# Attention of layer 0 as a pipeline over tiles, with 32x32 products set between wide products of other tiles

## The chip, the cores and the metric

One Trainium2 chip, one of its cores. The metric is device time in microseconds (us) of one execution, the median of three runs. Engines are named as in the profile: PE multiplies matrices (PEld is its weight load), DVE is the vector engine, ACT the scalar engine, POOL the general one, SP issues DMAs. Only PE writes products, into PSUM banks of 128 x 512 fp32; DVE and ACT read them out.

## The reference

Two layers over x (32 x 32 x 512, 1024 rows) and a context. Each has a cross-attention, a self-attention and a mixture of experts. The part that the change touches is the middle of layer 0: a causal self-attention of 16 heads, then a "latent" attention of 16 heads of width 16 whose output goes through a projection and a router.

```
x = x + _L0_attn_ref(_layernorm(x), qkv_weights)
    qkv = x @ W                      # 512 -> 3 * 512
    a = q k^T / sqrt(32), causal     # 32 x 32 per batch and head
    heads = softmax(a) @ v
x = x + _L0_ffn_ref(_layernorm(x), ...)
    Q, K, V = hs @ q_w + q_b, hs @ k_w + k_b, hs @ v_w + v_b
    ao = softmax(Q[..., :16] K^T / 4) @ V
    mla_out = ao @ o_w + o_b
    probs = softmax(mla_out @ router_w + router_b)
    ... experts on mla_out, chosen by probs (a later phase)
```

## The kernel before

The kernel runs six phases one after the other, with a barrier of all engines between them; `phase_self0` is the second, and the only one that changes. It holds x as T = 8 tiles of 128 rows (four batches of 32 rows each). For every tile it does nine steps: normalise and transpose (`x_T`), the three products Q, K, V (`qkv`), scores of 16 heads (`scores0`), the weighted sums (`sum0`), then the same again for the latent attention (`x_T`, `latent_qkv`, `scores1`, `sum1`) and the output product (`out`). A product of 128 x 512 is four steps in depth (two for `out`), written by `product` as plain fp32 matmuls. The heads are 32 x 32 matmuls: `heads` issues 64 of them for a tile and a step, four batches side by side in four quarters of the array. Each fp32 matmul, wide or small, has two records in the trace.

The order is written by `staggered`: tiles go in two groups of two, the second one step behind the first, and the loop `pe.Fori(0, T // SL)` runs twice over four tiles. So on PE a whole step of one group stands behind a whole step of the other: 24 wide products, then 256 small ones, and so on. Every engine works through its list in order; semaphores (`r_ready`, `r_free`, `at_ready`, `at_free`) say when a PSUM bank is written or read. When all tiles are through, `router_tensor`, `router_scalar` and `router_vector` transpose the eight tiles of output rows, multiply them by the router's weights and take the softmax; the phase of the experts starts behind that.

Of the kernel before, what the change touches and what calls it, by code (L numbers as in the profile page):

```python
# [18 lines left out]
F32 = mybir.dt.float32  # L19
F32R = mybir.dt.float32r  # L20
# [5 lines left out]
ds = bass.ds  # L26
# [12 lines left out]
E = 8  # L39
# [670 lines left out]
def phase_self0(nc, core):  # L710

    A, x, tab = core.A, core.x, core.tab
    with ExitStack() as ctx:
        sb = lambda name, shape, dt=F32: ctx.enter_context(nc.sbuf_tensor("s0_" + name, shape, dt))
        sem = semaphores(nc, ctx, "s0_")
        sems = lambda name: [sem(f"{name}{s}") for s in range(SL)]
        LC = 3 * LAT

        wqkv = sb("wqkv", [P, K, 3 * D])
        latw = sb("latw", [P, K, LC])
        latb = sb("latb", [P, LC])
        latow = sb("latow", [P, 2, D])
        latob = sb("latob", [P, D])
        rw = sb("rw", [P, K, E])
        rb = sb("rb", [P, E])
        slots = lambda name, shape: [sb(f"{name}{s}", shape) for s in range(SL)]
        stats, mv, veps, rstd = slots("stats", [P, 6]), slots("mv", [P, 2]), slots("veps", [P, 1]), slots("rstd", [P, 1])
        mhalf = sb("mhalf", [P, 1])  # L730
        xn, xT = slots("xn", [P, D]), slots("xT", [P, K, P])
        qT, kT, kn, vn = slots("qT", [P, H, 32]), slots("kT", [P, LAT]), slots("kn", [P, D]), slots("vn", [P, D])
        qpad = slots("qpad", [P, H, 32])
        sm, pT = slots("sm", [P, H, S]), slots("pT", [P, H, S])
        nm, rs, ri = slots("nm", [P, H]), slots("rs", [P, H]), slots("ri", [P, H])
        ao, aoT = slots("ao", [P, LAT]), slots("aoT", [P, 2, P])
        lg, lmax, lsum, linv = sb("lg", [P, T, E]), sb("lmax", [P, T]), sb("lsum", [P, T]), sb("linv", [P, T])

        R = [ctx.enter_context(nc.psum_tensor(f"s0_R{s}", [P, 512], F32)) for s in range(SL)]
        AT = ctx.enter_context(nc.psum_tensor("s0_AT", [P, SL, 512], F32))  # L740

        wqkv_in, weights_in = sem("wqkv_in"), sem("weights_in")
        WEIGHTS = 16 * 6
        mhalf_set, qpad_zero = sem("mhalf_set"), sem("qpad_zero")
        var_ready, rstd_ready, xn_ready = sems("var_ready"), sems("rstd_ready"), sems("xn_ready")
        r_ready = sems("r_ready")
        r_free = sems("r_free")
        qT_ready, xn_added = sems("qT_ready"), sems("xn_added")
        heads_begun = sem("heads_begun")
        at_ready, at_free = sems("at_ready"), sems("at_free")  # L750
        shifted, exp_done, pT_ready = sems("shifted"), sems("exp_done"), sems("pT_ready")
        ao_ready = sems("ao_ready")
        logits_made, lshift, lexp = sem("logits_made"), sem("lshift"), sem("lexp")
        rows_stored = sem("rows_stored")


        XT0, UQ, UK, UV, XT1, ULQK, ULV, UAO, UO = range(9)
        USES = 9

        SCORE0, PV0, SCORE1, PV1 = range(4)  # L760


        GROUPS = ((0, 1), (2, 3))
# [3 lines left out]
        def ready(eng, s, it, n):  # L767
            eng.wait_ge(r_ready[s], USES * it + n + 1)

        def at_made(eng, s, it, n):  # L770
            eng.wait_ge(at_ready[s], 4 * it + n + 1)

        @block.sync
        def _(sp):
            sp.dma_start(wqkv[:], A["wqkv"].rearrange("(k p) n -> p k n", p=P)).then_inc(wqkv_in, 16)
            for t, a in ((latw, "lat_w"), (latow, "lat_ow"), (rw, "rw0")):
                sp.dma_start(t[:], A[a].rearrange("(k p) n -> p k n", p=P)).then_inc(weights_in, 16)
            for t, a in ((latb, "lat_b"), (latob, "lat_ob"), (rb, "rb0")):
                sp.dma_start(t[:], A[a].partition_broadcast(P)).then_inc(weights_in, 16)
            for t in range(T):  # L780
                sp.wait_ge(r_free[t % SL], USES * (t // SL) + UO + 2)
                sp.dma_start(core.rows_out[P * t:P * t + P, :], core.rows[:, t, :]).then_inc(rows_stored, 16)
            sp.wait_ge(rows_stored, 16 * T)

        @block.gpsimd
        def _(pool):
            pool.memset(mhalf[:], -0.5).then_inc(mhalf_set, 1)
            pool.wait_ge(mhalf_set, 1)

            def rsqrt(k):  # L790
                def step(it, slots):
                    for s in slots:
                        pool.drain()
                        pool.wait_ge(var_ready[s], 2 * it + k + 1)
                        pool.tensor_tensor(rstd[s][:], veps[s][:], mhalf[:], ALU.pow).then_inc(rstd_ready[s], 1)
                return step

            def add_normed(it, slots):

                for s in slots:  # L800
                    pool.wait_ge(xn_ready[s], 2 * it + 2)
                    pool.tensor_tensor(x[:, ds(SL * it + s, 1), :].rearrange("p a d -> p (a d)"),
                                       x[:, ds(SL * it + s, 1), :].rearrange("p a d -> p (a d)"), xn[s][:], ALU.add).then_inc(xn_added[s], 1)
            for added in xn_added:
                pool.sem_inc(added, 1)
            with pool.Fori(0, T // SL) as it:
                staggered([rsqrt(0), None, None, rsqrt(1), add_normed, None, None, None, None], GROUPS, it)

        @block.vector
        def _(dve):  # L810
            def tile(it, s):
                return x[:, ds(SL * it + s, 1), :].rearrange("p a d -> p (a d)")

            def norm(it, slots, k):

                for s in slots:
                    dve.drain()
                    dve.bn_stats(stats[s][:], tile(it, s))
                for s in slots:
                    dve.drain()  # L820
                    dve.bn_aggr(mv[s][:], stats[s][:])
                for s in slots:
                    dve.drain()
                    dve.tensor_scalar(veps[s][:], mv[s][:, 1:2], EPS, None, ALU.add).then_inc(var_ready[s], 1)
                for s in slots:
                    dve.wait_ge(rstd_ready[s], 2 * it + k + 1)
                    if k == 0:
                        dve.wait_ge(xn_added[s], it + 1)
                    if k > 0:
                        ready(dve, s, it, XT0)  # L830
                    dve.tensor_scalar(xn[s][:], tile(it, s), mv[s][:, 0:1], rstd[s][:, 0:1],
                                      ALU.subtract, ALU.mult).then_inc(xn_ready[s], 1)

            def exps(it, slots, k):

                for s in slots:
                    dve.drain()
                    dve.wait_ge(exp_done[s], 2 * it + k + 1)
                    dve.transpose(pT[s][:].rearrange("p h q -> p (h q)"), sm[s][:].rearrange("p h q -> p (h q)")).then_inc(pT_ready[s], 1)
                    dve.tensor_reduce(rs[s][:], sm[s][:], X, ALU.add)  # L840
                for s in slots:
                    dve.drain()
                    dve.reciprocal(ri[s][:], rs[s][:])

            def norm0(it, slots):
                norm(it, slots, 0)

            def q_T(it, slots):
                for s in slots:
                    dve.drain()  # L850
                    ready(dve, s, it, UQ)
                    dve.transpose(qT[s][:].rearrange("p h q -> p (h q)"), R[s][:]).then_inc(r_free[s], 1)

            def softmax0(it, slots):
                for s in slots:
                    at_made(dve, s, it, SCORE0)
                    dve.scalar_tensor_tensor(sm[s][:], AT[:, s, :].rearrange("p (h k) -> p h k", h=H), float(DH) ** -0.5,
                                             tab("causal").unsqueeze(1).to_broadcast([P, H, S]), ALU.mult, ALU.min)\
                       .then_inc(at_free[s], 1)
                for s in slots:  # L860
                    dve.drain()
                    dve.tensor_reduce(nm[s][:], sm[s][:], X, ALU.max, negate=True)
                for s in slots:
                    dve.drain()
                    dve.tensor_tensor(sm[s][:], sm[s][:], nm[s][:].unsqueeze(2).to_broadcast([P, H, S]), ALU.add)\
                       .then_inc(shifted[s], 1)
                exps(it, slots, 0)

            def add_heads(it, slots):
                for s in slots:  # L870
                    dve.drain()
                    at_made(dve, s, it, PV0)
# [55 lines left out]
            for s in range(SL):  # L928
                last = dve.memset(qpad[s][:], 0.0)
# [1026 lines left out]
```

## Time and profile before

| | |
|---|---|
| runs | 2013.92, 2016.9, 2017.08 us, median 2016.9 |
| the profiled execution | 2019.07 us, its span (first to last instruction) 2017.2 us |
| PE busy | 1801.9 us (89%) |
| DVE, ACT, POOL busy | 937.1, 618.7, 500.2 us |
| the phase that changes | 570.41 to 871.13 us of the span, 300.72 us |
| PE busy in it | 234.73 us, granted clock 0.81 on the mean |

The phase begins with the issue of its first weight load and ends where the next phase's first instruction starts behind the barrier. What the change takes from or adds to this stretch is taken from or added to the time, since all engines meet at both ends of it. The granted clock is that of TensorE: 1.00 is 2.4 GHz, 0.50 is 1.2 GHz.

### The profile page before, as it was taken

How to read it: one execution, taken by the hardware profiler on the slowest of the kernel's cores; microseconds unless marked ns; L12 is line 12 of the kernel's file. 1: busy time of each engine (PE TensorE's matmuls, PEld its weight loads, DVE VectorE, ACT ScalarE, POOL GpSimd, SP SyncE). 2: the span in 40 equal slices, each digit the busy share in tenths (PEclk: the TensorE clock that was granted, in tenths of full speed). 3: DMA queues.
4: the chain of work that ended last, by engine and by line, in shares of the span. 5: the costliest groups of instructions: out<-in, count | busy, mean ns of one | idle time of the engine just before them, and what ended most of it. 6: DMA issues, size and time to landing. Idle time of an engine off the chain costs nothing. (4 is left out here: it accounts for less than half of the span.)

```text
span 2017.2 us, 38858 instructions
## 1 busy us (share of the span) xinstructions
PE 1801.9 (89%) x14860; PEld 1341.8 (67%) x14861; DVE 937.1 (46%) x1486; ACT 618.7 (31%) x1294; POOL 500.2 (25%) x394
## 2 busy tenths in 40 slices
PE   7999999999877787769999977678699999999996
PEld 5777777777634545458888842325588888888885
DVE  2444444444425534355547413635807483866800
ACT  2333333333211011015555521122133333333332
POOL 1211111111000001015555520000134443343432
PEclk9999999999977797769999977878699999999998
DMA  7211111010030000055656727350716364654612
GB/s 244 81 43 32 42 52 42 25 47 21 2 118 3 8 18 2 18 169 154 170 150 187 222 61 277 141 188 21 236 40 192 100 193 118 195 169 138 195 21 58
DMA packets 112036, 211.43 MB, mean 105 GB/s; under 512 B 8680, under 2 KB 29288, under 8 KB 111920
## 3 DMA queue, kind: packets, MB, share of 16 engines
q1 hardware_dynamic: 101648, 186.09, 27.2%
q0 software_dynamic: 10304, 24.12, 6.6%
q8 instruction: 65, 1.06, 0.2%
q14 instruction: 19, 0.16, 0.0%
HBM read 188.88 MB, written 23.40 MB: 105 GB/s over the span
## 5 line engine op out<-in xcount | busy, mean ns | idle before, releaser
L1356 POOL TENSOR_TENSOR x_hl<-rows,x_hh 128x512 fp32r<-128x512 f32 x138 | 189.7, 1375 | 266.2 <-ACT x_hh L1400 265.3
L1480 PE MATMUL x_YP<-x_w2l,x_hh 128*128 128x512 f32 x552 | 229.3, 415 | 4.7 <-DVE x_w2l L1309 4.1
L1458 PE MATMUL x_HP<-x_w1l,x_xh 128*128 128x512 f32 x552 | 221.5, 401 | 3.9 <-ACT x_xh L1379 3.9
L1307 DVE CAST x_w1h<-x_stage 128x1024 fp32r<-128x1024 f32 x96 | 111.4, 1160 | 231.7 <-PE x_HP L1463 230.1
L1481 PE MATMUL x_YP<-x_w2h,x_hh 128*128 128x512 f32 x552 | 217.6, 394 | 0.0
L1459 PE MATMUL x_HP<-x_w1h,x_xh 128*128 128x512 f32 x552 | 217.3, 394 | 0.0
L1385 ACT ACTIVATE rows<-x_HP 128x512 f32<-128x512 f32 x138 | 82.6, 599 | 371.4 <-PE x_HP L1463 371.4
L308 POOL TENSOR_TENSOR c_ctxl<-c_raw,c_ctxh 128x1024 fp32r<-128x1024 f32 x30 | 71.2, 2374 | 386.0 <-ACT c_ctxh L464 386.0
L1484 PE MATMUL x_YP<-x_w2h,x_hl 128*128 128x512 f32 x552 | 149.6, 393 | 0.0
L1463 PE MATMUL x_HP<-x_w1h,x_xl 128*128 128x512 f32 x552 | 149.6, 393 | 0.0
L1309 DVE TENSOR_TENSOR x_w2l<-x_stage,x_w2h 128x1024 fp32r<-128x1024 f32 x96 | 125.1, 1303 | 7.2
L486 ACT ACTIVATE c_sm<-c_sm,c_nmax 128x257 f32<-128x257 f32 x128 | 64.2, 503 | 207.3 <-DVE c_nmax L415 207.3
L1309 DVE TENSOR_TENSOR x_w1l<-x_stage,x_w1h 128x1024 fp32r<-128x1024 f32 x96 | 122.2, 1273 | 7.2
L1307 DVE CAST x_w2h<-x_stage 128x1024 fp32r<-128x1024 f32 x96 | 105.7, 1101 | 37.7 <-PE x_YP L1484 37.6
L1458 PEld LDWEIGHTS x_HP<-x_w1l,x_xh 128*128 128x128 f32 x552 | 104.8, 190 | 25.3 <-DVE x_w1l L1309 3.8
L1484 PEld LDWEIGHTS x_YP<-x_w2h,x_hl 128*128 128x128 f32 x552 | 104.2, 189 | 24.2
L1463 PEld LDWEIGHTS x_HP<-x_w1h,x_xl 128*128 128x128 f32 x552 | 104.7, 190 | 22.7
L1480 PEld LDWEIGHTS x_YP<-x_w2l,x_hh 128*128 128x128 f32 x552 | 104.5, 189 | 22.9 <-DVE x_w2l L1309 4.4
L103 PE MATMUL c_KV<-c_ctxl,c_wkh 128*128 128x512 f32 x256 | 107.9, 421 | 13.2 <-DVE c_ctxl L372 13.2
L1343 POOL TENSOR_TENSOR x_xl<-rows,x_xh 128x512 fp32r<-128x512 f32 x46 | 69.1, 1502 | 201.8 <-ACT x_xh L1379 201.8
L1459 PEld LDWEIGHTS x_HP<-x_w1h,x_xh 128*128 128x128 f32 x552 | 104.9, 190 | 20.7
L1481 PEld LDWEIGHTS x_YP<-x_w2h,x_hh 128*128 128x128 f32 x552 | 104.6, 190 | 18.4
(265 smaller groups left out, 3164.4 us busy)
## 6 DMA issues: line engine op xcount, KB each, us to landing
x_stage<-in_w SPq DMA_DIRECT2D x192, 512.0 KB, 4.2
l_ctxT<-in_ctxT SPq DMA_DIRECT2D x32, 516.0 KB, 7.8
c_raw<-in_ctxT SPq DMA_DIRECT2D x32, 512.0 KB, 3.8
l_ctxn<-in_ctx SPq DMA_DIRECT2D x32, 512.0 KB, 6.5
c_maskt<-in_mask SPq DMA_DIRECT2D x8, 514.0 KB, 4.4
rows_out<-rows SPq DMA_DIRECT2D x16, 256.0 KB, 2.0
sums<-x SPq DMA_DIRECT2D x2, 2048.0 KB, 12.7
s_wqkv<-in_wqkv SPq DMA_DIRECT2D x1, 3072.0 KB, 10.1
```

The lines of the kernel that those rows point to most:

```text
L103: pe.matmul(out, x_high, w_low, start=first, stop=False)
L308: pool.tensor_tensor(ctxl[:, slot, :, e, :], raw[:, r], ctxh[:, slot, :, e, :].bitcast(F32), ALU.subtract).then_inc(ctx_split, 1)
L1307: dve.tensor_copy(high, stage[:, q % RING])
L1309: dve.tensor_tensor(low, stage[:, q % RING], high.bitcast(F32), ALU.subtract).then_inc(split, 1)
L1356: pool.tensor_tensor(hl[:, 4 * c:4 * c + 4, :].rearrange("p k n -> p (k n)"), g[c % 2], hh[:, 4 * c:4 * c + 4, :].rearrange("p k n -> p (k ...
L1385: act.activation(h[c % 2], HP[:, c % 2, :], ACT.Copy).then_inc(h_copied, 1)
L1458: pe.matmul(HP[:, c % 2, :], xh[:, k, :], w1l[:, k, cols], start=(k == 0), stop=False)
L1459: pe.matmul(HP[:, c % 2, :], xh[:, k, :], w1h[:, k, cols], start=False, stop=False)
L1463: op = pe.matmul(HP[:, c % 2, :], xl[:, k, :], w1h[:, k, cols], start=False, stop=(k == K - 1))
L1480: pe.matmul(YP[:, 0, :], hh[:, k, :], w2l[:, k, :], start=(k == 0), stop=False)
L1481: pe.matmul(YP[:, 0, :], hh[:, k, :], w2h[:, k, :], start=False, stop=False)
L1484: op = pe.matmul(YP[:, 0, :], hl[:, k, :], w2h[:, k, :], start=False, stop=(k == NF - 1))
```

## The change

`phase_self0` is written anew; the shared helpers and the other phases stay. There are four parts.

1. **Three passes.** Each weight chunk (Q, K, V, LQK, LV, OUT) and each transposed activation is split into a rounded high part (an fp32r copy, by ACT) and a low part (the difference, by DVE or POOL). `project` multiplies high by low, high by high and low by high: three fp32r matmuls where one fp32 matmul stood. The splits of the weights are made once, at the start of the phase.
2. **Periods.** The loop over groups of tiles is gone. Program order goes through periods j = -1 to 11, written out in full. In period j PE works on Q, K, V and scores of tile j, on the sums and the latent products of tile j-1, on the latent sums and the output product of tile j-2, and on the router of tiles j-3 and j-4.
3. **Small between wide.** Behind every four small matmuls (one head of four batches) PE's list has one wide matmul of another tile's product, as long as there are any: 12 of Q beside the sums, 12 of V beside the latent sums, 12 of LQK beside the scores, 6 of OUT beside the latent scores. K and LV stand by themselves.
4. **Router tile by tile.** Transposes and router products are in the periods; only the softmax over all tiles is left for the end.

```diff
-            def product(s, it, n, lhs, rhs, w):
-                free(s, it, n)
-                for k in range(len(lhs)):
-                    op = pe.matmul(R[s][:, 0:w], lhs[k], rhs[k], start=(k == 0), stop=(k == len(lhs) - 1))
-                op.then_inc(r_ready[s], 1)
...
-            with pe.Fori(0, T // SL) as it:
-                staggered([x_T(0, XT0), qkv, scores0, sum0, x_T(1, XT1), latent_qkv, scores1, sum1, out], GROUPS, it)
...
-            router_tensor(pe, core, R, xT, rw, AT[:, 0, :], r_ready, r_free, USES * (T // SL), rows_made, logits_made)
...
+        PERIODS = range(-1, T + 4)
...
+            def low_chunk(c):
+                dve.wait_ge(chunk_high[c], 1)
+                dve.tensor_tensor(low[c][:], raw[c][:], high[c][:].bitcast(F32), ALU.subtract).then_inc(chunk_low[c], 1)
...
+            def high_chunk(c):
+                act.wait_ge(chunk_in[c], 16)
+                act.activation(high[c][:], raw[c][:], ACT.Copy).then_inc(chunk_high[c], 1)
...
+            def project(name, t, i, x_high, x_low, low_ready):
+
+                deep, out = DEEP[name], bank(name, t)[:, 0:WIDE[name]]
+                if i == 0:
+                    open_bank(name, t)
+                    if t == 0:
+                        pe.wait_ge(chunk_low[name], 1)
+                if i == 2 * deep:
+                    low_ready()
+                if i < 2 * deep:
+                    op = pe.matmul(out, x_high[:, i // 2, :], (low, high)[i % 2][name][:, i // 2, :], start=(i == 0), stop=False)
+                else:
+                    op = pe.matmul(out, x_low[:, i - 2 * deep, :], high[name][:, i - 2 * deep, :], start=False, stop=(i == 3 * deep - 1))
+                if i == 3 * deep - 1:
+                    op.then_inc(made[place[name, t][0]], 1)
...
+            def heads(out, w, h, lhs, rhs, done):
+
+                for b in range(NB):
+                    rows = slice(S * b, S * b + S)
+                    op = pe.matmul(out[rows, w * h:w * h + w], lhs[rows, h, :], rhs(rows), start=(h == 0), stop=(h == H - 1),
+                                   skip_group_check=True)
+                if h == H - 1:
+                    op.then_inc(done, 1)
...
+            for j in PERIODS:
                 for h in range(H):
...
+                    if is_tile(j - 1):
+                        sums(j - 1, h)
+                    if is_tile(j) and h < 3 * K:
+                        self_project("Q", j, h)
+                for i in range(3 * K):
+                    if is_tile(j):
+                        self_project("K", j, i)
+                for h in range(H):
+                    if is_tile(j - 2):
+                        latent_sums(j - 2, h)
+                    if is_tile(j) and h < 3 * K:
+                        self_project("V", j, h)
+                if is_tile(j - 1):
+                    pe.wait_ge(xn_ready[1], j)
+                    transposes("XT1", j - 1, xn[1], K)
+                for h in range(H):
+                    if is_tile(j):
+                        scores(j, h)
+                    if is_tile(j - 1) and h >= H - 3 * K:
+                        latent_project("LQK", j - 1, h - (H - 3 * K))
+                for i in range(3 * K):
+                    if is_tile(j - 1):
+                        latent_project("LV", j - 1, i)
+                if is_tile(j - 2):
+                    pe.wait_ge(ao_ready, j - 1)
+                    transposes("AOT", j - 2, ao, 2)
+                if is_tile(j + 1):
+                    pe.wait_ge(xn_ready[0], j + 2)
+                    transposes("XT0", j + 1, xn[0], K)
+                for h in range(H):
+                    if is_tile(j - 1):
+                        latent_scores(j - 1, h)
+                    if is_tile(j - 2) and 8 <= h < 14:
+                        out_project(j - 2, h - 8)
...
+                        pe.wait_ge(biases_in, BIASES)
+                    logits(j - 4)
+                if is_tile(j - 3):
+                    wait_read(pe, "OUT", j - 3)
+                    transposes("ROWST", j - 3, core.rows[:, j - 3, :], K)
```

On PE, the first loop over four tiles stood as follows before, in its middle (s_R and s_AT are PSUM banks, s_xT the transposed activations, s_qT, s_kn, s_pT, s_vn the heads' operands):

```order
L989 MATMUL s_R<-s_wqkv,s_xT 128x512 x24
L978 REGISTER_ALU
L994 REGISTER_ALU
L999 MATMUL s_AT<-s_vn,s_pT 32x32 x128
L999 MATMUL s_AT<-s_kn,s_qT 32x32 x128
L1006 REGISTER_ALU
L983 MATMUL s_R<-table,s_xn 128x128 x8
L999 MATMUL s_AT<-s_vn,s_pT 32x32 x128
L974 REGISTER_ALU
L989 MATMUL s_R<-s_latw,s_xT 128x512 x8
```

Wide and small products stood in blocks there. The start of a period in the changed kernel reads so on PE (s_PV and s_R are PSUM banks, s_lowQ and s_highQ the two parts of the Q weights):

```order
L1131 MATMUL s_R<-s_rw,s_rowsT 128x8 x4
L1054 MATMUL s_R<-table,rows 128x128 x4
L1092 MATMUL s_PV<-s_vn,s_pT 32x32 x4
L1067 MATMUL s_R<-s_lowQ,s_xh 128x512
L1092 MATMUL s_PV<-s_vn,s_pT 32x32 x4
L1067 MATMUL s_R<-s_highQ,s_xh 128x512
L1092 MATMUL s_PV<-s_vn,s_pT 32x32 x4
L1067 MATMUL s_R<-s_lowQ,s_xh 128x512
L1092 MATMUL s_PV<-s_vn,s_pT 32x32 x4
L1067 MATMUL s_R<-s_highQ,s_xh 128x512
```

Four small matmuls and one wide matmul now take turns, twelve times over. At the end of the phase PE's list before held all of the router in one block:

```order
L989 MATMUL s_R<-s_latow,s_aoT 128x512 x4
L1054 REGISTER_ALU
L1054 COMPARE_AND_BRANCH
L670 MATMUL s_R<-table,rows 128x128 x16
L675 MATMUL s_AT<-s_rw,s_xT 128x8 x16
L670 MATMUL s_R<-table,rows 128x128 x16
L675 MATMUL s_AT<-s_rw,s_xT 128x8 x16
```

The changed kernel's list ends with the last tile's chain, one step behind the other:

```order
L1092 MATMUL s_PV<-s_lvn,s_pT 32x16 x64
L1054 MATMUL s_R<-table,s_ao 128x128 x2
L1067 MATMUL s_R<-s_lowOUT,s_aoh 128x512
L1067 MATMUL s_R<-s_highOUT,s_aoh 128x512
L1067 MATMUL s_R<-s_lowOUT,s_aoh 128x512
L1067 MATMUL s_R<-s_highOUT,s_aoh 128x512
L1069 MATMUL s_R<-s_highOUT,s_aol 128x512 x2
L1131 MATMUL s_R<-s_rw,s_rowsT 128x8 x4
L1054 MATMUL s_R<-table,rows 128x128 x4
L1131 MATMUL s_R<-s_rw,s_rowsT 128x8 x4
```

Two of the eight tiles' transposes and three of their router products are still behind the last output product. On ACT, the first periods of the changed kernel have this order (s_raw, s_high: weights as loaded and their rounded copies; s_sm: the scores for the exponential):

```order
L1001 ACTIVATE s_xh<-s_R 128x512
L993 ACTIVATE s_highK<-s_rawK 128x2048
L993 ACTIVATE s_highV<-s_rawV 128x2048
L997 ACTIVATE s_kn<-s_R 128x512
L997 ACTIVATE s_vn<-s_R 128x512
L1001 ACTIVATE s_xh<-s_R 128x512
L993 ACTIVATE s_highLQK<-s_rawLQK 128x2048
L993 ACTIVATE s_highLV<-s_rawLV 128x1024
L993 ACTIVATE s_highOUT<-s_rawOUT 128x1024
L1009 ACTIVATE s_sm<-s_sm 128x512
```

Six weight copies are new on ACT, and three of them stand ahead of the first exponential.

## Rows read from the trace of the kernel before

**Rows 1.** The page: span, busy time of each engine.

```profile
span 2017.2 us, 38858 instructions
PE 1801.9 (89%) x14860; PEld 1341.8 (67%) x14861; DVE 937.1 (46%) x1486; ACT 618.7 (31%) x1294; POOL 500.2 (25%) x394
```

**Rows 2.** Stretches of the phase: length, engines' busy time (instructions), clock, DMA share, GB/s.

```profile
570.41:580.61 10.20, 1.97 (x8) 1.57 (x9) 5.09 (x12) 1.19 (x2) 1.20 (x3) 0.50 0.89 344
580.61:721.97 141.36, 111.06 (x2265) 65.47 (x2265) 60.91 (x120) 14.77 (x27) 10.19 (x12) 0.83 0.08 27
628.36:652.07 23.71, 12.05 (x778) 10.99 (x777) 13.72 (x25) 2.83 (x5) 3.85 (x4) 0.65 0.01 4
721.97:855.48 133.51, 109.11 (x2258) 63.92 (x2257) 57.07 (x111) 14.77 (x27) 9.11 (x10) 0.83 0.02 6
855.48:871.13 15.65, 12.60 (x97) 12.50 (x95) 2.00 (x7) 4.71 (x9) 0.00 (x0) 0.77 0.09 35
570.41:871.13 300.72, 234.73 (x4624) 143.46 (x4624) 125.07 (x250) 35.45 (x65) 20.50 (x25) 0.81 0.08 29
```

**Rows 3.** PE's timeline, plain fp32 products (two records each) and a transpose of two tiles.

```profile
614.43 14.00 PE L989 MATMUL s_R<-s_wqkv,s_xT 128*128 128x512 f32 x32 [0.98 <-DVE s_qT L852]
664.29 1.04 PE L983 MATMUL s_R<-table,s_xn 128*128 128x128 f32 x8
857.23 3.83 PE L675 MATMUL s_AT<-s_rw,s_xT 128*128 128x8 f32 x32
```

**Rows 4.** Timeline of PE in an earlier phase: three-pass wide products around sixteen small.

```profile
48.35 0.39 PE L104 MATMUL c_KV<-c_ctxh,c_wkl 128*128 128x512 f32 x1
48.58 0.40 PE L105 MATMUL c_KV<-c_ctxh,c_wkh 128*128 128x512 f32 x1
48.90 0.66 PE L546 MATMUL c_SC<-c_kT,c_qT 32*32 32x257 f32 x16
49.50 0.50 PE L103 MATMUL c_KV<-c_ctxl,c_wkh 128*128 128x512 f32 x1
49.84 0.40 PE L104 MATMUL c_KV<-c_ctxh,c_wkl 128*128 128x512 f32 x1
```

**Rows 5.** Timeline of PE, small products at both clocks: start, length, instructions, idle before.

```profile
603.97 2.42 PE L999 MATMUL s_AT<-s_kn,s_qT 32*32 32x32 f32 x256
606.32 1.98 PE L989 MATMUL s_R<-s_wqkv,s_xT 128*128 128x512 f32 x4
...
628.36 2.19 PE L999 MATMUL s_AT<-s_vn,s_pT 32*32 32x32 f32 x217
632.47 0.54 PE L999 MATMUL s_AT<-s_vn,s_pT 32*32 32x32 f32 x39 [1.91 <-issue]
632.86 0.94 PE L999 MATMUL s_AT<-s_kn,s_qT 32*32 32x32 f32 x88
636.73 1.93 PE L999 MATMUL s_AT<-s_kn,s_qT 32*32 32x32 f32 x128 [2.93 <-issue]
641.07 0.76 PE L999 MATMUL s_AT<-s_kn,s_qT 32*32 32x32 f32 x40 [2.40 <-issue]
```

**Rows 6.** Waits in the phase: who waited, us in total, times, longest.

```profile
PE s_AT L999 <- issue: 42.6, 21, 2.9
```

**Rows 7.** Groups by line, 603.97 to 606.2: count, busy us, mean ns of one.

```profile
L999 PE MATMUL s_AT<-s_kn,s_qT 32*32 32x32 f32 x256 | 2.4, 193 | 0.0
```

**Rows 8.** The same stretch, the weight loads (PEld).

```profile
48.35 0.19 PEld L105 LDWEIGHTS c_KV<-c_ctxh,c_wkh 128*128 128x128 f32 x1
48.90 0.18 PEld L546 LDWEIGHTS c_SC<-c_kT,c_qT 32*32 32x32 f32 x16 [0.36 <-issue]
49.49 0.19 PEld L103 LDWEIGHTS c_KV<-c_ctxl,c_wkh 128*128 128x128 f32 x1 [0.41 <-issue]
49.60 0.19 PEld L104 LDWEIGHTS c_KV<-c_ctxh,c_wkl 128*128 128x128 f32 x1
```

**Rows 9.** DMA issues: size, time to landing.

```profile
rows<-in_wk SPq DMA_DIRECT2D x1, 1024.0 KB, 5.7
```

**Rows 10.** Groups by line: work like that of the weight splits; then the softmax's steps.

```profile
L467 ACT ACTIVATE c_wkh<-rows 128x2048 fp32r<-128x2048 f32 x1 | 1.9, 1910 | 4.5 <-DMA rows<-in_wk 4.5
L369 DVE TENSOR_TENSOR c_wkl<-rows,c_wkh 128x2048 fp32r<-128x2048 f32 x1 | 2.3, 2293 | 8.3 <-ACT c_wkh L467 8.3
L857 DVE SCALAR_TENSOR_TENSOR s_sm<-s_AT,table 128x512 f32<-128x512 f32 x8 | 5.5, 690 | 24.5 <-PE s_AT L999 24.5
L839 DVE STREAM_TRANSPOSE s_pT<-s_sm 128x512 f32<-128x512 f32 x16 | 11.4, 711 | 1.7 <-issue 0.7
```

**Rows 11.** PE's timeline in the last phase, three-pass products where the clock is 0.50.

```profile
897.36 0.63 PE L1459 MATMUL x_HP<-x_w1h,x_xh 128*128 128x512 f32 x1
897.78 0.63 PE L1458 MATMUL x_HP<-x_w1l,x_xh 128*128 128x512 f32 x1
```

**Rows 12.** Timeline of DVE and POOL at the end of the phase.

```profile
868.12 0.22 DVE L697 TENSOR_TENSOR s_lg<-s_AT,s_rb 128x64 f32<-128x64 f32 x1 [11.66 <-PE s_AT L675]
...
871.13 0.18 POOL L1323 MEMSET x_scan<- 128x104 f32 x1 [70.43 <-POOLq L90]
```

More of the change, by code:

```diff
@@ L749, in phase_self0 @@
[L749 to L763, printed above, removed]
+        wide = lambda a, k: a.rearrange("p (k n) -> p k n", k=k)
@@ new lines, in phase_self0 @@
+        CHUNKS = ("Q", "K", "V", "LQK", "LV", "OUT")
+        DEEP = {c: K for c in CHUNKS} | {"OUT": 2}
+        WIDE = {c: D for c in CHUNKS} | {"LV": LAT}
+        raw = {c: sb("raw" + c, [P, DEEP[c], WIDE[c]]) for c in CHUNKS}
+        high = {c: sb("high" + c, [P, DEEP[c], WIDE[c]], F32R) for c in CHUNKS}
+        low = {c: sb("low" + c, [P, DEEP[c], WIDE[c]], F32R) for c in CHUNKS}
+        latb, latob = sb("latb", [P, LC]), sb("latob", [P, D])
+        rw, rb = sb("rw", [P, K, E]), sb("rb", [P, E])
@@ L798, in add_normed, with rsqrt @@
[L798 to L807, printed above, removed]
+            def rsqrt(n, t):
+                pool.wait_ge(var_ready[n], t + 1)
+                pool.tensor_tensor(rstd[n][:], veps[n][:], mhalf[:], ALU.pow).then_inc(rstd_ready[n], 1)
@@ new lines, in low_chunk @@
+            def low_chunk(c):
+                pool.wait_ge(chunk_high[c], 1)
+                pool.tensor_tensor(low[c][:], raw[c][:], high[c][:].bitcast(F32), ALU.subtract).then_inc(chunk_low[c], 1)
+            for j in PERIODS:
+                if is_tile(j - 1):
+                    rsqrt(1, j - 1)
+                    pool.wait_ge(xn_ready[1], j)
+                    pool.tensor_tensor(x[:, j - 1, :], x[:, j - 1, :], xn[1][:], ALU.add).then_inc(x_added, 1)
+                if is_tile(j + 1):
+                    rsqrt(0, j + 1)
+                if j == 0:
+                    for c in ("LQK", "LV", "OUT"):
+                        low_chunk(c)
@@ L848, in q_T @@
[L848 to L867, printed above, removed]
@@ new lines, in _ @@
+            for j in PERIODS:
+                if is_tile(j):
+                    if j == 0:
+                        high_chunk("V")
+                    copy("K", j, kn[:])
+                    copy("V", j, vn[:])
+                if is_tile(j - 1):
+                    high_x(1, j - 1)
+                if is_tile(j - 2):
+                    high_ao(j - 2)
+                if j == -1:
+                    high_chunk("Q")
+                if is_tile(j + 1):
+                    high_x(0, j + 1)
+                if j == -1:
+                    high_chunk("K")
+                if j == 0:
+                    for c in ("LQK", "LV", "OUT"):
+                        high_chunk(c)
+                if is_tile(j):
+                    exps(0, j, 1.0)
+                if is_tile(j - 1):
+                    exps(1, j - 1, float(KPH) ** -0.5)
+                if is_tile(j - 3):
+                    rows_T(j - 3)
@@ new lines, in latent_sums, with logits @@
+            def latent_sums(t, h):
+                if h == 0:
+                    wait_read(pe, "LV", t)
+                    pe.wait_ge(pT_ready[1], t + 1)
+                    pe.wait_ge(heads_read, min(t + 2, T))
+                heads(PV, KPH, h, pT[1], lambda rows: lvn[rows, KPH * h:KPH * h + KPH], pv_made[1])
+            def logits(t):
+                open_bank("LG", t)
+                wait_read(pe, "ROWST", t)
+                for k in range(K):
+                    op = pe.matmul(bank("LG", t)[:, 0:E], rowsT[:, k, :], rw[:, k, :], start=(k == 0), stop=(k == K - 1))
+                op.then_inc(made[place["LG", t][0]], 1)
```

471 lines of the change are left out of this document (251 added, 220 removed).

## The prediction

> **What bounds the kernel now.** I read the page first: PE is busy 89% of the span, every other engine under half [rows 1], so PE's time or PE's waiting sets the end. Then the changed phase in stretches [rows 2]: 10.20 us until the first wide product can start, 141.36 and 133.51 us for the two passes over four tiles, 15.65 us of router and softmax, together 300.72 us. In the passes PE is busy 111 and 109 us, at a mean clock of 0.83, and DVE, the next one, is busy 125.07 us of the whole phase, 15.6 per tile. A tile costs 34.4 us in the passes ((141.36 + 133.51) / 8) and 36.3 with its share of the router. PE decides, and loses in three places.
>
> First, plain fp32: 32 records take 14.00 us at full clock [rows 3], 0.43 each without the tail of the last, so a step of two records is 0.86 us. A three-pass step is three matmuls of 0.23 us (48.35 to 48.58, [rows 4]), 0.69 us. A tile has 18 steps of 512 columns and 4 of 256: 17.1 us against 13.8.
>
> Second, gaps inside the small products. In 628.36 to 641.83 PE stands idle 1.91, 2.93 and 2.40 us in the middle of a series, with no releaser, after 217, 127 and 128 records [rows 5]. In the phase such gaps ahead of small products come to 42.6 us in 21 places [rows 6], 5.3 us per tile; a few stand at a series' start and may hide a wait.
>
> Third, the clock: 0.83 in the passes, and 0.65 where the small products stand (628.36 to 652.07, [rows 2]).
>
> **What the change does to a tile.** The three passes take 3.3 us off the wide work of a tile. The gaps should go, because small products no longer come in long series. Set against this is the price of the new order: in 42 places per tile (12 Q, 12 V, 12 LQK, 6 OUT) PE changes from four small matmuls to one wide one and back.
>
> The earlier phase shows both changes [rows 4]. A wide matmul after a wide one starts 0.23 us later. The small ones start 0.32 us after the last wide one (48.58 to 48.90): 0.09 more. The first wide matmul after small ones starts 0.07 us before the recorded end of the last small one (48.90 + 0.66 = 49.56 against 49.50; in the changed phase 606.39 against 606.32, [rows 5]), and its successor follows 0.34 us later instead of 0.23: 0.11 more. The weight loads show why [rows 8]: between wide matmuls the next load starts with the matmul before it (48.35, 48.35), after small ones it starts only when these are through (49.49).
>
> One embedded step at full clock is therefore: wide matmul recorded for 0.50 us, the small ones start 0.07 before its end, 0.43; eight records of small matmuls, 8.7 ns apart ((2.42 - 0.19) / 255, with 0.19 for a single one, [rows 5, 7]) and 0.19 for the last, less 0.07, 0.18. Together 0.61, and I take 0.62. Apart from each other the same work would cost 0.23 + 0.07 = 0.30. So 42 steps cost 26.0 us, of which 13.4 are changing over.
>
> Two rules of the Trainium skill stand against each other here. "TensorEngine Tiling", Key Properties, says that a change of tiling mode drains the engine; the rows above agree and give the price. "TensorE: Matmul & The Clock Gate", Part 2, says that the engine's reorder window pulls weight loads ahead of matmuls that are still running; here that holds from wide to wide and not from small to wide. By the first a step is 0.62 us, by the second near 0.30.
>
> The rest of a period at full clock: 22 heads without a partner at 0.07, 1.5; K, 12 x 0.23 and its two changes, 3.0; LV, 12 of half width, which no row shows: between 0.11 (half of 0.23) and 0.23, I take 0.115, since plain fp32 halves too, 1.4; 14 transposes at 0.13 (1.04 / 8, [rows 3]), 1.8; the router's four products, 32 records for four tiles in 3.83 us, 0.96; eight more changes, 0.8; PE's wait for ACT between the second transpose and LQK (copy of V, then the high part, 0.6 each), 0.5. **A full period is 36.0 us**, 35.0 before the router joins in. DVE has its 15.6 plus two low parts of 0.69 and some waits, 18 us: it stays hidden, and so do ACT and POOL. In the steady state the change gains next to nothing: 36.0 against 36.3.
>
> **The ends.** Now only one tile is in front, so chains lie open.
>
> To the first wide product: 1 MB lands in 5.7 us [rows 9], ACT rounds it in 1.91 and DVE subtracts in 2.29 [rows 10]: 10.2 with the semaphores, as before (3 MB, 10.20).
>
> Period 0: Q at the slow clock, 12 x 0.43 ([rows 11]), 5.2; K 2.7; a wait for V's low part, which DVE makes behind the query transpose and a variance, 1.7; V 2.7; scores 1.2; then PE has nothing until the first softmax is through, 7.0, because ACT rounds LQK, LV and OUT (1.91 + 2 x 1.05, the latter half of a 128x2048 copy and its fixed part) ahead of the first exponential, and DVE's transpose of 0.71 follows. 20.5.
>
> Period 1: two embedded stretches fewer (no latent sums, no output), but the chains of the latent queries and of the softmax (three DVE steps of 0.69, exponential, transpose, [rows 10]) are open: 7.7 + 2.9 + 2.7 + 1.5 + 7.8 + 1.9 + 1.8, and 3.7 of waits, 30.
>
> Periods 2 and 3 at 35.0, 4 to 7 at 36.0: 214.
>
> Drain, from period 8: sums alone 2.6; heads, variance, rsqrt and normalisation on DVE and POOL 3.4; transpose and high part 1.3; LQK and LV at the slow clock 7; latent queries 2.5; latent scores with OUT 5 to 6; router 1.5: 24. Then the last latent softmax, sums, output product 10; last router products 4; softmax and barrier 3 (868.12 to 871.13 in the old phase, [rows 12]). 41.
>
> 10.2 + 20.5 + 30 + 214 + 41 = 315.7 us, against 300.72: **15 us slower, with the clock up.**
>
> **The clock.** Where a step runs at 0.50, wide matmuls are 0.42 apart [rows 11], the two changes cost about twice 0.20, and eight small records about 0.15 (40 in 0.76, [rows 5]): about 0.98 against 0.62. There are 282 embedded steps in all (7 x 12 Q, 6 x 12 V, 7 x 12 LQK, 7 x 6 OUT). None slow: nothing. All slow: 102 us. The old passes, with blocks of small products and gaps, have 0.83, a third of the time slow; the earlier phase of [rows 4], which alternates too, in longer series, runs at full clock; the gaps will be gone. I take a sixth, 47 steps, 17 us.
>
> Sum: 2019.07 + 15 + 17 = 2051 for a profiled execution; that one was 2.2 us above the median, so **2049 us**.
>
> **The rivals.**
> *The changes are cheap* (weight loads of the next kind pulled ahead when series are short). For it: matmuls of one kind do overlap, and no row shows just four small ones between single wide ones. Against it: in every row, small to wide waits for the end. With 0.30 a step the phase is 90 us shorter: 2049 - 90 = 1959, and with half of that 2004. It turns from slower to faster where a step, the clock included, drops, from a mean of 0.68 with the slow sixth, below 0.57 us (282 x 0.11 = 32). Chance 0.24. The reorder window of the Trainium skill's "TensorE: Matmul & The Clock Gate", Part 2, would make this case.
> *The clock stays low in the embedded stretches.* For it: wide matmuls fill only 0.23 of the 0.62 us there, and where the small products of the old phase stand the clock was 0.65 on the mean. Against it: K and LV are dense in each period. 2049 + 85 = 2134 at most, 2090 with half. Chance 0.18.
> *The gaps stay* (whatever makes them goes by the count of instructions, which hardly falls): 42.6 us, 2092. Against it: the first 217 records after a wide block came without one, and a period spreads its 512 records over 36 us, where the starved series got 128 in 4.3. Chance 0.04.
> *Nothing to tell*: a mean step of 0.55 to 0.58, or ends that are 32 us shorter than I hold. Chance 0.05.
>
> **How the numbers follow.** My forecast, slower at mostly full clock, has 0.49, with a range of its own of 2028 to 2080. Slower: 0.49 + 0.18 + 0.04 = 0.71; within 0.2% (4 us, about what a measurement tells from no change) 0.05; faster 0.24. The range for 8 in 10 leaves out the full saving (under 1970) and a clock that is low nearly throughout (over 2115): 1970 to 2115.
>
> **What would show it.** In the changed profile the phase should be some 330 us long. In the embedded stretches, wide matmuls should start 0.62 us apart at clock 1.00; K's 0.23 apart. PE should be idle some 7 us before the first sums, and gaps without a releaser should be found only where small products stand alone. If the embedded ones start 0.3 to 0.5 us apart, the price of changing is wrong and the kernel is faster; if they start 0.9 or more apart with PEclk at 0.50, the clock decides.

## The result and the profile after

The change makes the kernel slower: 2051.35 us (median of 4 runs, 2046.16 to 2063.6) against 2016.99 us for the kernel before on the same chip (4 runs, 2013.92 to 2024.0). The ratio is 1.0181, with a 95% interval of 1.0149 to 1.0214. The forecast was 2049. The execution that was profiled is the longest of the four, 2063.6 us, 12 us above the median; how much of these 12 us lies in the phase below is not measured.

The page of the changed kernel answers [rows 1]: PE is busy 77.5 us longer in a span that is 44.6 us longer.

```profile
span 2061.8 us, 39067 instructions
PE 1879.4 (91%) x15036; PEld 1400.6 (68%) x15037; DVE 952.1 (46%) x1516; ACT 628.2 (30%) x1300; POOL 510.3 (25%) x398
```

The changed phase by stretches answers [rows 2]: up to the first wide product, then period 0, periods 1, 2 and 3 (each from the first sums of one tile to those of the next), periods 4 to 7 together, the drain, and last the whole phase.

```profile
571.79:581.15 9.36, 0.95 (x4) 0.57 (x5) 4.01 (x6) 3.73 (x3) 1.10 (x3) 0.65 0.90 328
581.15:600.79 19.64, 12.33 (x168) 9.50 (x169) 10.78 (x14) 8.48 (x9) 5.75 (x2) 0.85 0.40 146
600.79:634.56 33.77, 30.70 (x452) 19.47 (x453) 11.94 (x26) 2.91 (x5) 8.31 (x6) 0.78 0.01 2
634.56:681.33 46.77, 46.77 (x589) 27.88 (x593) 16.14 (x34) 3.92 (x7) 2.38 (x3) 0.64 0.01 2
681.33:715.84 34.51, 34.29 (x609) 21.01 (x601) 16.54 (x34) 4.04 (x7) 2.37 (x3) 1.00 0.03 10
715.84:871.38 155.54, 154.44 (x2398) 95.02 (x2397) 63.55 (x132) 17.36 (x31) 8.95 (x11) 0.88 0.03 9
871.38:912.72 41.34, 29.93 (x601) 23.96 (x600) 15.61 (x39) 5.04 (x10) 1.82 (x2) 0.67 0.06 21
571.79:912.72 340.93, 309.40 (x4800) 197.42 (x4800) 138.56 (x280) 45.48 (x71) 30.68 (x29) 0.81 0.07 25
```

PE's time decides more than before: it is busy 309.40 us of 340.93, where it was 234.73 of 300.72. The clean reading of the new order is period 3: 34.51 us at clock 1.00, PE busy for 34.29 of it. Period 2 does nearly the same work (the router's transposes join in only behind it) in 46.77 us at clock 0.64. In PE's timeline the embedded steps of the two periods stand as follows, first at clock 0.50, then at 1.00:

```profile
636.96 0.80 PE L1067 MATMUL s_R<-s_highQ,s_xh 128*128 128x512 f32 x1
637.68 0.33 PE L1092 MATMUL s_PV<-s_vn,s_pT 32*32 32x32 f32 x8
637.94 0.80 PE L1067 MATMUL s_R<-s_lowQ,s_xh 128*128 128x512 f32 x1
...
682.12 0.50 PE L1067 MATMUL s_R<-s_highQ,s_xh 128*128 128x512 f32 x1
682.55 0.26 PE L1092 MATMUL s_PV<-s_vn,s_pT 32*32 32x32 f32 x8
682.75 0.51 PE L1067 MATMUL s_R<-s_lowQ,s_xh 128*128 128x512 f32 x1
```

From wide to wide it is 0.98 us at the low clock (637.94 - 636.96) and 0.63 at the high one (682.75 - 682.12). An embedded step is one wide product with the four small matmuls behind it. Of the 261 places where four small matmuls stand between two wide products (six of them between K and V), 55 began at clock 0.50. PE's weight loads in that place show where the time lies:

```profile
681.93 0.15 PEld L1092 LDWEIGHTS s_PV<-s_vn,s_pT 32*32 32x32 f32 x8 [0.24 <-issue]
682.12 0.19 PEld L1067 LDWEIGHTS s_R<-s_highQ,s_xh 128*128 128x128 f32 x1
682.55 0.15 PEld L1092 LDWEIGHTS s_PV<-s_vn,s_pT 32*32 32x32 f32 x8 [0.24 <-issue]
682.75 0.19 PEld L1067 LDWEIGHTS s_R<-s_lowQ,s_xh 128*128 128x128 f32 x1
```

No load of the other kind starts early: the small ones begin 0.43 us after the wide load (682.55 - 682.12), together with their products, and the wide one (682.75) only when the small loads are through (682.55 + 0.15).

The waits of PE in the phase, against [rows 6]:

```profile
PE s_PV L1092 <- DVE s_pT L915: 8.2, 2, 5.7
...
PE s_R L1067 <- DVE s_lowQ L860: 5.8, 1, 5.8
...
PE s_PV L1092 <- issue: 1.8, 2, 1.6
```

The gaps without a releaser fell from 42.6 us in 21 places to 1.8 in 2. Both of these stand in the drain, where small products stand alone; none stands between embedded steps:

```profile
875.85 1.04 PE L1092 MATMUL s_PV<-s_lvn,s_pT 32*32 32x16 f32 x62 [0.22 <-issue]
...
894.85 1.54 PE L1092 MATMUL s_PV<-s_lvn,s_pT 32*32 32x16 f32 x128 [1.56 <-issue]
```

### The profile page after: what moved, and what is told of

Read it like the earlier page. It is cut to its first block and busy times, and to the rows that moved or that the text cites. A ratio compares the mean times of both kernels' runs of the same rounds, so it can differ in the third digit from the quotient of the medians.

```text
span 2061.8 us, 39067 instructions
## 1 busy us (share of the span) xinstructions
PE 1879.4 (91%) x15036; PEld 1400.6 (68%) x15037; DVE 952.1 (46%) x1516; ACT 628.2 (30%) x1300; POOL 510.3 (25%) x398
```

## The experiments

Each was run against the kernel before on the same chip; e1 to e3 ran on one chip, e4 to e7 on a second, e8 to e11 on a third, so medians are best compared within one of these groups, and ratios across them. "From the first wide product" is the length from there to the end of the phase in the trace, and the clock is PE's mean over it; for the kernel before it is 290.52 us (141.36 + 133.51 + 15.65, [rows 2]).

| run | median us | ratio, 95% interval | from the first wide product, us | clock |
|---|---|---|---|---|
| the change | 2051.35 | 1.0181 [1.0149, 1.0214] | 331.57 | 0.82 |
| e1, Q's wide products in halves | 2113.91 | 1.0457 [1.0416, 1.0499] | 385.58 | 0.76 |
| e2, groups of four heads | 1969.4 | 0.9746 [0.9718, 0.9773] | 237.93 | 0.92 |
| e3, blocks of sixteen heads | 1947.31 | 0.9649 [0.9618, 0.968] | 220.81 | 0.91 |
| e9, the same again | 1949.29 | 0.9657 [0.9634, 0.968] | 218.80 | 0.92 |
| e8, the change with plain fp32 | 1996.09 | 0.9885 [0.9859, 0.9911] | 273.68 | 0.91 |
| e5, blocks with plain fp32 | 1962.54 | 0.9686 [0.9653, 0.972] | 243.10 | 0.90 |
| e11, the same again | 1961.69 | 0.9721 [0.9695, 0.9746] | 239.46 | 0.91 |
| e4, blocks, first exponential earlier | 1949.22 | 0.9628 [0.9603, 0.9653] | 217.47 | 0.92 |
| e10, the same again | 1950.45 | 0.9655 [0.963, 0.9679] | 217.71 | 0.93 |
| e6, blocks, Q first | 1950.51 | 0.9645 [0.9629, 0.9662] | 218.00 | 0.94 |
| e7, blocks, Q first, exponential earlier | 1953.8 | 0.966 [0.9632, 0.9687] | 224.39 | 0.91 |

My theory: each place where PE goes from four small products to a wide one and back costs 0.32 us at full clock, and the low clock adds to it. The rival: the phase is long because of its open chains at both ends and in its dependences, and the number of changes matters little. Counted in the traces of the phase, PE goes from a small matmul to a wide one (products, transposes and router together) 304 times in the changed kernel, 388 times in e1, 97 in e2, 30 in the blocks of sixteen, with three passes or plain, and 116 in e8. The expectations below count the embedded products alone, which leaves out the small matmuls that stand behind the last of them.

### More changes of kind, the same products (e1)

```
                 for h in range(H):
-                    if is_tile(j - 1):
-                        sums(j - 1, h)
-                    if is_tile(j) and h < 3 * K:
-                        self_project("Q", j, h)
+                    for half in range(2):
+                        if is_tile(j - 1):
+                            sums(j - 1, h, range(2 * half, 2 * half + 2))
+                        if is_tile(j) and h < 3 * K:
+                            self_project("Q", j, h, (half,))
```

> The twelve wide matmuls of Q that stand between small ones are cut into two halves of 256 columns, and each head's four small matmuls into two pairs, so the same products change between wide and small twice as often, in 7 x 12 = 84 places. Theory (each change from small to wide and back costs about 0.32 us whatever the work between): 84 x 0.32 = 27 us more than the changed kernel, about 2078 us, and in the trace the starts of half-wide matmuls in Q's stretch 0.47 us apart at full clock. Rival one (changes are cheap, the ends of the pipeline cost the time): no more than 5 us more. Rival two (the low clock is what costs): the same 0.6 us per head where the clock is 1.00, and more stretches at 0.50.

Measured: 62.6 us more than the change by the medians (2113.91 - 2051.35), 36 above the 2078 of the theory; by the two ratios it is 56, give or take 11, and by the two traces 54.0 (385.58 - 331.57). PE's timeline of e1 in period 1:

```profile
600.80 0.32 PE L1097 MATMUL s_PV<-s_vn,s_pT 32*32 32x32 f32 x4
601.04 0.58 PE L1068 MATMUL s_R<-s_lowQ,s_xh 128*128 128x256 f32 x1
601.56 0.32 PE L1097 MATMUL s_PV<-s_vn,s_pT 32*32 32x32 f32 x4
601.80 0.58 PE L1068 MATMUL s_R<-s_highQ,s_xh 128*128 128x256 f32 x1
```

Here a half step takes 0.76 us (601.80 - 601.04), at clock 0.50. The 20 half steps at clock 1.00 took 0.494 (median), where half of a whole step is 0.31: an added change costs 2 x 0.494 - 0.627 = 0.36, and 84 of them 30 us. That refutes rival two's unchanged 0.6 us per head (two half steps are 0.99), and rival one's 5 us in all. Of the 54.0 us in the traces 24 are left, and they go with the clock: 135 of 161 half steps began at 0.50, and the mean is 0.76 against 0.82. So the price was right, but the theory had put the clock at nothing, and here it fell as the order was broken up further. It doesn't follow the number of changes all the way: e2 with 97 stands at 0.92, e3 with 30 at 0.91.

### Fewer changes (e2, e3)

```
+            def together(small, small_t, wide, wide_t, count, first=0):
+
+                groups = [h for h in range(H) if h % 4 == 4 - 1 and h >= first]
+                for h in range(H):
+                    if is_tile(small_t):
+                        small(small_t, h)
+                    if h in groups and is_tile(wide_t):
+                        n = groups.index(h)
+                        for i in range(count * n // len(groups), count * (n + 1) // len(groups)):
+                            wide(wide_t, i)
...
-                for h in range(H):
-                    if is_tile(j - 1):
-                        sums(j - 1, h)
-                    if is_tile(j) and h < 3 * K:
-                        self_project("Q", j, h)
+                together(sums, j - 1, lambda t, i: self_project("Q", t, i), j, 3 * K)
```

(and so for the other three stretches; e3 has 16 in place of 4, so that all small products of a stretch stand ahead of all its wide ones).

> Four heads (16 small matmuls) stand together, then three wide ones. Places of change fall from 282 to 94. Theory: 188 x 0.32 = 60 us less than the changed kernel, and 10 less where fewer steps run at the low clock: about 1981 us, faster than the kernel before. Rival one (the ends of the pipeline): within 10 us of 2051. Rival two (gaps without a releaser return as soon as small products stand together): a gap of about 2 us per stretch, 28 stretches, 55 us given back, about 2036.

> All 16 heads of a step (64 small matmuls), then all its wide ones: about 28 places of change are left. Theory without gaps: 254 x 0.32 = 81 us less than the changed kernel, and the low clock mostly gone: about 1960 us. Theory with gaps: a series of 128 records is as long as those that were followed by gaps in the old kernel, so some of them return; with 1 us per series in 32 series 1990 us. Rival (the ends of the pipeline): within 10 us of 2051.

Measured: 1969.4 and 1947.31 us, both below the theory (1981; 1960 without gaps). With 97 places of change where there were 304 the time is 82 us less than the change, with 30 it is 104 us less (by the ratios 88 and 107). That is 0.40 us per place taken away in the first step (82 / 207) and 0.33 (22.1 / 67) in the second. Part of the first is the clock, 0.92 against 0.82; in the second the clock is nearly the same (0.92 and 0.91), so the price is read from it. PE's timeline of e3 in a full period:

```profile
647.06 1.31 PE L1092 MATMUL s_PV<-s_vn,s_pT 32*32 32x32 f32 x128 [0.53 <-issue]
648.30 0.50 PE L1067 MATMUL s_R<-s_lowQ,s_xh 128*128 128x512 f32 x1
648.64 0.40 PE L1067 MATMUL s_R<-s_highQ,s_xh 128*128 128x512 f32 x1
648.87 0.39 PE L1067 MATMUL s_R<-s_lowQ,s_xh 128*128 128x512 f32 x1
...
654.01 1.14 PE L1092 MATMUL s_PV<-s_lvn,s_pT 32*32 32x16 f32 x115
656.04 0.30 PE L1092 MATMUL s_PV<-s_lvn,s_pT 32*32 32x16 f32 x13 [0.89 <-issue]
```

The wide products stand 0.34 and then 0.23 us apart, as in [rows 4], and sums and Q together take 4.1 us (647.06 to 651.16, where K begins) in place of the 7.87 that they take in period 3 of the changed kernel (681.33 to 689.20). The gaps of the kernel before come back only a little, with series of 128 records where there were 256 and more. From the waits of e3:

```profile
PE s_PV L1092 <- DVE s_pT L915: 8.2, 2, 5.7
...
PE s_PV L1092 <- issue: 5.2, 5, 1.9
```

The open wait for the first softmax is the same 5.7 us as in the changed kernel. The rival falls: with the same waits at its start, and a drain that is only 5 us shorter (36.2 against 41.3), the stretch from the first wide product on is 111 us shorter.

### The embedding without the three passes (e8)

```
-                    op = pe.matmul(out, x_high[:, i // 2, :], (low, high)[i % 2][name][:, i // 2, :], start=(i == 0), stop=False)
...
+                op = pe.matmul(out, x_high[:, i, :], raw[name][:, i, :], start=(i == 0), stop=(i == deep - 1))
...
-                    if is_tile(j) and h < 3 * K:
+                    if is_tile(wide_t) and first <= h < first + count:
```

> The changed kernel's embedding, one wide product after each head's four small ones, with plain fp32 wide products: the change without its three passes. A projection is then 4 wide products where it was 12, so 14 are embedded per tile where there were 42. No weight is split. Theory (each change of kind and back costs 0.32 us at full clock): a period loses 28 x 0.32 = 9.0 us and gains 3.3 us of longer wide products, 5.7 us less, 45 for eight tiles; the fill gives 8 more; and the clock, which the embedded steps had low for 55 of 261 steps (some 18 us), gives half of that: 2051 - 45 - 8 - 9 = 1989, about the middle between 1975 and 2000, so faster than before (2017), which the change with its three passes is not. Rival (the change loses by its order and its open ends, not by the number of changes): the longer products are added to it, 2051 + 26 - 8 = 2069.

Measured: 1996.09 us, 7 above the theory and 73 below the rival. In PE's timeline one wide product is now two records, 0.43 us apart:

```profile
693.71 1.13 PE L1039 MATMUL s_R<-s_rawV,s_xh 128*128 128x512 f32 x2
694.76 0.25 PE L1056 MATMUL s_PV<-s_lvn,s_pT 32*32 32x16 f32 x8
694.94 1.12 PE L1039 MATMUL s_R<-s_rawV,s_xh 128*128 128x512 f32 x2
```

A step is 1.23 us (694.94 - 693.71; the median is 1.25 beside Q, LQK and OUT) against 0.86 + 0.07 apart from each other: 0.30 to 0.32 for the change and back, the same price. But a tile pays it 14 times and not 42 times. So the new order with plain products is 1.15% faster than the kernel before, although its products are embedded and not because of it: the same plain products in blocks (e11 below, on the same chip) take 1961.69 us, 34 less. The traces of these two differ by as much (273.68 - 239.46), at the same clock (0.91), with 116 places of change against 30. Some 4 of the 34 us are gaps without a releaser, which come to 8.9 us in e8:

```profile
PE s_PV L1056 <- issue: 4.5, 3, 2.6
PE s_SC L1056 <- issue: 4.4, 3, 1.6
```

The other 30 are 0.35 us per place. With the three passes, which turn each product into three instructions and so into three places, embedding costs 104 us against the blocks (e3; 107 by the ratios), and that makes the kernel slower than before.

### The three passes without the embedding (e5, e11)

e5 and its repeat e11 are the blocks of sixteen with the plain products of e8.

> The blocks of sixteen with plain fp32 wide products in place of the three passes, as in the kernel before: no weight is split, no low part is made, ScalarE copies the transposed tiles as they are. Theory: a step is 0.86 us against 0.69, 3.3 us per tile and 26 for the phase; the fill is shorter, since nothing waits for a weight's high and low part (about 4.2 us ahead of Q and some 4 ahead of the first sums), 8. Sum: 1947 + 26 - 8 = about 1965, and still faster than before, because the order and the missing gaps carry most of the gain. Rival 1 (the split of the products carries the gain, as the wide work is longer and denser): 1985 or more. Rival 2 (a denser PE keeps the clock up, so the longer products cost little): 1950.

> The blocks of sixteen with plain fp32 wide products again. Its trace has the wide products 0.88 us per step against 0.69, and the phase ends 18.6 us later than with three passes, as forecast (18); its median was 7 us above that of the blocks of sixteen, after the shift between the two chips. Theory: 18 us above the blocks of sixteen on the same chip (a ratio of 0.974). Rival (a busier PE keeps a higher clock, and part of it comes back): 7 us above (0.9685).

Measured on one chip: 12.4 us above the blocks of sixteen (1961.69 against 1949.29), between the theory's 18 and the rival's 7; the first pair, on two chips, gave 7 by the ratios (0.9686 against 0.9649). PE's timeline of e11:

```profile
581.69 3.60 PE L1039 MATMUL s_R<-s_rawK,s_xh 128*128 128x512 f32 x8
585.12 3.60 PE L1039 MATMUL s_R<-s_rawV,s_xh 128*128 128x512 f32 x8
...
647.47 3.70 PE L1039 MATMUL s_R<-s_rawQ,s_xh 128*128 128x512 f32 x8
651.01 3.60 PE L1039 MATMUL s_R<-s_rawK,s_xh 128*128 128x512 f32 x8
```

Four steps between wide products alone take 3.43 us (585.12 - 581.69), 0.86 each, as forecast for e5; the 0.88 of the second forecast (3.54 / 4, 651.01 - 647.47) has the change behind the sums in it. The phase ends 16.9 us later than in e9 (815.17 against 798.30). By the two intervals the difference is 13 us, give or take 7, which leaves the theory in and the rival at its edge; the clock is the same in both (0.91, 0.92), which speaks against the rival. So the three passes are worth some 13 us here, and the order alone, with plain products, 58 (2019.28 - 1961.69). What of the 58 belongs to the periods, to the router tile by tile and to the gaps was not taken apart; the gaps alone fall from 42.6 to 4.8 us (e11).

### The open ends (e4, e6, e7, e10)

e4: ACT takes the first exponential ahead of three weight copies. e6: a period begins with Q, the sums come behind it, and K and V stand together ahead of the latent sums. e7: both.

```
+                if is_tile(j):
+                    exps(0, j, 1.0)
                 if j == 0:
                     for c in ("LQK", "LV", "OUT"):
                         high_chunk(c)
-                if is_tile(j):
-                    exps(0, j, 1.0)
```

> The blocks of sixteen as before (1947.3 us), and ScalarE in period 0 takes the first exponential ahead of its high parts of LQK, LV and OUT. Products and data are the same. Theory (the fill is an open chain, and those three copies, 1.9 + 2 x 1.05 us, stand in it): PE's wait ahead of the first sums goes from 5.7 us to about 2, and the time falls by 3.5 us, to about 1944, if LQK's high and low parts are still there when period 1 asks for them (13 us later; each is made in 2 to 5 us). Rival (the wait only moves to LQK's low part, which GpSimd makes after the high part): no change, 1947, and a new wait of 3 to 4 us at LQK of period 1.

> Blocks without any embedding on the side of the first softmax: in a period PE does the projection Q first, then the sums of the last tile's softmax, then K, V, the latent sums, and the rest as in the blocks of sixteen. So Q of the next tile covers the wait for the last softmax. Products and data are the same; the changes between wide and small products become fewer by some 5 per period. Theory: the wait ahead of the sums (5.7 us in period 0, about 1 to 2 in each later period of the blocks of sixteen) is filled with Q's 2.8 us, and each removed change gives 0.32 us: 5 to 12 us less than 1947, about 1939. Rival (other chains end last in a period: heads, variance and transposes before LQK become late because the sums now start 2.8 us later): no change or up to 10 us slower, with the wait at LQK or at the second transpose.

> Both together: Q first, and the first exponential ahead of the high parts of LQK, LV and OUT. If the two cover the same wait in period 0 (Q of period 1 fills 2.8 of 5.7 us), the second one still gives about 2 us: about 1937. If they add up, 1935. If Q first is the wrong order, the same as the blocks of sixteen with the exponential first, give or take.

> The blocks of sixteen again, for a comparison with the next two on one chip: 0.965 of the kernel before.

> The blocks of sixteen with the first exponential ahead of three weight copies again. Its trace had the phase end 5.4 us earlier than the blocks of sixteen (796.3 against 801.7), its median was the same within the interval. Theory: 4 to 5 us less than the blocks of sixteen on the same chip, a ratio of 0.9630. Rival (later phases give it back, as the stretch behind the phase was 7.6 us longer in that trace): the same ratio as the blocks of sixteen.

Measured: no difference to the blocks of sixteen that can be told, in any of the three; the forecasts of 3.5 to 12 us less failed, and "no change", which the rivals allowed, held. The new wait at LQK that e4's rival expected does not show either. The waits of e10, and then those of e6:

```profile
PE s_PV L1092 <- DVE s_pT L915: 5.7, 2, 3.2
...
PE s_R L1054 <- DVE s_xn L850: 2.7, 2, 1.9
```

```profile
PE s_SC L1092 <- issue: 8.4, 6, 1.6
...
PE s_PV L1092 <- DVE s_hm L865: 2.9, 1, 2.9
PE s_PV L1092 <- DVE s_pT L915: 2.0, 1, 2.0
```

The exponential's move takes 2.5 us off the first wait for the softmax (5.7 to 3.2), where 3.5 were forecast; but the next wait, for the normalised tile, grows from 1.6 to 2.7, and from the first wide product to the end the phase is 1.1 us shorter than e9's. Two executions of the same blocks (e3, e9) differ by 2.0 there. With Q first the wait for the softmax falls from 8.2 to 2.0, but gaps without a releaser, now ahead of the scores, grow from 5.2 to 8.4. I had also counted wrong: the changes do not become fewer, there are about eight in a period either way. In e7 the trace has 6.4 us of waiting for the normalised tile (1.6 in e9) and a lower clock than in e6. The shortest order that these runs show is the blocks of sixteen, with or without these edits: 3.5% below the kernel before.

## Why the prediction was right, point by point

**The step.** 0.62 us was taken for an embedded step; at clock 1.00 the medians are 0.627 (Q, LQK), 0.613 (V, whose small products have 16 columns) and 0.620 (OUT). The price of a change was read from one place of an earlier phase with longer series [rows 4, 8], and it held for series of four. The Trainium skill's "TensorEngine Tiling (Array Packing)", Key Properties, says that a change of tiling mode drains the engine; these traces agree, at 0.30 to 0.36 us for the two changes of a step. The reorder window that the Trainium skill's "TensorE: Matmul & The Clock Gate", Part 2, tells of does not pull a weight load across such a change in the rows above (682.55, 682.75).

**The steady state.** Taken: 35.0 us before the router, 36.0 with it. Periods at a full clock had 34.51 (period 3) and, from the starts of the sums, 35.35 and 35.37 (periods 4 and 7). The three passes' 3.3 us per tile, the gaps' 5.3 and the changes' 13.4 are all there: between wide products a plain step is 0.86 us (e11) and three passes are 3 x 0.23, 42.6 us of gaps became 1.8, and 42 steps at 0.627 - 0.30 are 13.7.

**The ends.** Fill 9.36 (10.2 taken), period 0 19.64 (20.5), PE's wait ahead of the first sums 5.73 (7.0), drain 41.34 (41). Period 1 took 33.77, not 30: this term was mis-sized, because it was reckoned at full clock and had 0.78.

**The clock.** 55 of 261 steps began at clock 0.50, where 47 of 282 were taken. In the profiled execution the slow periods are 1, 2, 5 and 6, which are 3.8, 11.8, 4.6 and 8.2 us above their terms; all other terms together are 3.2 below. So the clock cost some 28 us in this execution. The embedded steps, which alone the forecast's 17 us priced, are 20 of them (55 x 0.36); the other 8 fell on work in the same slow stretches that it had reckoned at full clock. If the 12 us by which this execution lies above the median are clock too, it was about 16 in the median one; for that speaks the granted clock of the whole run, 0.919 here and 0.925 to 0.931 in the other three, but it isn't measured by stretch. That it came so near was partly luck: a sixth was a choice between nothing and all, and e1 shows how fast it moves.

**The rivals.** "The changes are cheap" is refuted by the step itself, and e2, e3 and e8 show what the case would have been worth: with few changes the same attention takes 1947 to 1996 us, where this rival gave 1959 to 2004. "The clock stays low" came about only in e1. "The gaps stay" is refuted (1.8 us).

**What I had not seen.** That embedding loses with either kind of product, and that the passes multiply the loss: it costs 34 us with plain products (1996.09 against 1961.69) and 104 with three passes (2051.35 against 1947.31). So three passes, worth some 13 us in blocks, lose about 60 when each is embedded (ratios of 0.9885 and 1.0181), because they multiply the number of changes. The gain over the kernel before comes from the new order of the tiles in blocks, which with plain products is 58 us.

## What to carry to other kernels

Count the places where PE goes from one tile size to another and back, and price each way there and back at 0.3 us before work is interleaved at that grain; interleave blocks, not single instructions. If a product is split into passes, count the changes again, since each pass is now a place of its own. And read the price from the distance between starts where the profile has it, even in another phase: one such place was enough here.

## What was not expected of the hardware

The clock changed with the order, and strongly: with 84 more places, 135 of the 161 half steps in e1 began at 0.50; in e2, in e8 and with blocks the mean was 0.90 to 0.94, while in the changed kernel it was 0.82. There PE was busy for all of period 2 (46.77 of 46.77 us), at a mean clock of 0.64. So a PE that is busy all the time is no sign of a high clock in these traces. What in its activity lets the clock fall was not measured apart.

The gaps without a releaser come where small products stand together: 42.6 us with series of 256 records and more, 5.2 with 128 between wide blocks (e3), none between embedded steps. But the length of a series does not decide alone. In e8, where series of some 100 records stand beside the embedded heads, they come to 8.9 us:

```profile
699.98 1.00 PE L1056 MATMUL s_SC<-s_kn,s_qT 32*32 32x32 f32 x95
702.33 0.28 PE L1056 MATMUL s_SC<-s_kn,s_qT 32*32 32x32 f32 x9 [1.35 <-issue]
```

In e6 one of 1.46 us comes after only 46 records (at 701.79). What makes them is open.
